# Softmax attentions of a long fused kernel: three PSUM banks for the second score products, and the transposed row maxima and the denominators moved into the banks of the first score products

**Trace summary.** One profiled execution on the slowest core, in us unless ns is written; L12 is line 12 of the kernel. 1 busy time (PEld: TensorE's weight loads), 2 busy tenths in 40 slices (PEclk: granted clock), 3 DMA queues, 4 the chain that ended last, 5 costly groups with the idle time before them and its releaser, 6 DMA issues. The chain is left out here.

```text
span 3880.5 us, 38725 instructions
## 1 busy us (share of the span) xinstructions
PE 2609.7 (67%) x11365; PEld 1661.5 (43%) x11366; DVE 2520.9 (65%) x4807; ACT 1473.8 (38%) x2226; POOL 589.0 (15%) x255
## 2 busy tenths in 40 slices
PE   2888887352433222334799994878778697699678
PEld 2443334230111111112688883555433586344367
DVE  4989885757777888774445552556555455566377
ACT  2444441214667667664222222222135122156321
POOL 0554453000000000000221210111110111200021
PEclk8999898575666566666899997899889798699889
DMA  1000000031000000000111101000041110522011
GB/s 56 13 12 9 13 8 18 16 140 44 22 23 1 22 22 22 22 1 32 49 41 49 49 8 46 1 0 0 8 135 46 33 43 19 183 50 61 18 37 35
DMA packets 46338, 136.43 MB, mean 35 GB/s; under 512 B 8568, under 2 KB 18816, under 8 KB 41600
## 3 DMA queue, kind: packets, MB, share of 16 engines
q1 hardware_dynamic: 46208, 135.01, 11.7%
HBM read 106.28 MB, written 28.31 MB: 35 GB/s over the span
## 5 line engine op out<-in xcount | busy, mean ns | idle before, releaser
L1373 ACT ACTIVATE l1a_over_s<-l1a_sc_s,l1a_ntau_s 128x1024 bf16<-128x1024 f32 x272 | 312.2, 1148 | 149.1 <-DVEq L1401 141.1
L1199 PE MATMUL ps<-ident,l1a_worst_s 128*1 128x128 f32 x8 | 3.0, 370 | 484.4 <-DVEq L1460 484.4
L1692 PE MATMUL ps<-m1e_x_part_s,m1e_up_part_s 128*128 128x512 f32 x1296 | 297.9, 391 | 22.0 <-POOL m1e_up_part_s L1788 15.9
L1254 DVE MAX8 l1a_cand_s<-ps 128x8 f32<-128x128 f32 x1024 | 218.6, 284 | 136.4 <-PE ps L1159 130.4
L1692 PEld LDWEIGHTS ps<-m1e_x_part_s,m1e_up_part_s 128*128 128x128 f32 x1296 | 243.8, 189 | 74.0 <-issue 23.7
L662 POOL TENSOR_TENSOR l0a_prob_sum_s<-l0a_prob_sum_s,l0a_probs_s 128x1024 f32<-128x1024 f32 x96 | 233.3, 2431 | 229.3 <-ACT l0a_probs_s L622 224.4
L622 ACT ACTIVATE l0a_probs_s<-l0a_clipped_s 128x1024 f32<-128x1024 f32 x128 | 135.5, 1058 | 308.6 <-DVE l0a_clipped_s L553 307.6
L1159 PE MATMUL ps<-l1a_ka_s,l1a_qa_s 128*128 128x512 f32 x256 | 146.4, 591 | 109.8 <-ACT l1a_sc_s L1325 89.6
L1325 ACT ACTIVATE l1a_sc_s<-ps 128x512 f32<-128x512 f32 x256 | 153.0, 598 | 171.8 <-DVE l1a_cand_s L1254 171.8
L1199 PEld LDWEIGHTS ps<-ident,l1a_worst_s 128*1 128x1 f32 x8 | 0.6, 79 | 491.2 <-issue 428.4
L948 DVE TENSOR_REDUCE l3a_shift_s<-ps 128x1 f32<-128x1024 f32 x128 | 151.3, 1220 | 86.9 <-PE ps L871 86.6
(11 more groups left out here) (516 smaller groups left out, 5978.3 us busy)
## 6 DMA issues: line engine op xcount, KB each, us to landing
m1ew_up_s<-m_up SPq DMA_DIRECT2D x9, 1536.0 KB, 6.5
l1a_ka_s<-l_k_parts SPq DMA_DIRECT2D x16, 512.0 KB, 7.7
l3a_ka_s<-l_k_parts SPq DMA_DIRECT2D x16, 512.0 KB, 8.2
m1ew_down_s<-m_down SPq DMA_DIRECT2D x9, 768.0 KB, 4.2
l0a_w_s<-l_w SPq DMA_DIRECT2D x16, 384.0 KB, 2.9
m3ew_up_s<-m_up SPq DMA_DIRECT2D x6, 768.0 KB, 4.1
l_v_groups<-l1p_v_all_s SPq DMA_DIRECT2D x2, 2048.0 KB, 7.1
l1a_qa_s<-l_q_parts SPq DMA_DIRECT2D x16, 256.0 KB, 5.9
```

What stands on the lines that cost most here:

```text
L1254: ins = nc.vector.max(T["cand"][:, r, 8 * (c + j * 4):8 * (c + j * 4) + 8], ps[:, f % 2, c * P:(c + 1) * P])
L1373: nc.scalar.activation(T["over"][:, :], T["sc"][:, r, :], ACT.Relu, bias=T["ntau"][:, r:r + 1], accum_out=T["total"][:, r:r + 1]).then_inc ...
L1692: ins = nc.tensor.matmul(ps[:, 2 * (u % 2) + way, :], up_parts[a][:, k, way, c, :], x_parts[b][:, k, half * BANK:(half + 1) * BANK], start ...
```

**Old kernel.**

- median of 3 runs: 3883.99 us (3883.28 to 3884.93)
- the profiled execution's own time: 3882.62 us
- its span in the profile: 3880.5 us
- mean granted TensorE clock over the span: 0.825
- TensorE matmul busy: 2609.7 us (67%)
- VectorE busy: 2520.9 us (65%)
- ScalarE busy: 1473.8 us (38%)
- DMA: 136.43 MB, mean 35 GB/s

**Computes.**

```python
def _attention(src, Wq, bq, Wk, bk, Wv, bv, Wo, bo):          # m2a: T = 512 keys
    q = (src @ Wq + bq).reshape(B, T, NHEAD, HEAD_DIM)
    ...
    scores = jnp.einsum('bqhd,bkhd->bhqk', q, k) * scale
    probs = jax.nn.softmax(scores, axis=-1)
    out = jnp.einsum('bhqk,bkhd->bqhd', probs, v).reshape(B, T, d)
    return out @ Wo + bo

def _L3_xattn_ref(input, memory, Wq, bq, Wk, bk, Wv, bv):      # l3a: 1024 keys
    ...
    logit = jnp.einsum('bhnd,bhmd->bhnm', q, k)
    attn = jax.nn.softmax(logit, axis=-1)
    out = jnp.einsum('bhnm,bhmd->bhnd', attn, v)
```

**Modification.** The second products take turns in three banks (4, 5, 6) instead of two, so each waits for the exponential three before it. The value products move to bank 7. The transposed maxima no longer have a bank of their own: they take one slot in the order of the pairs (banks 0 or 2), behind the second pair of the group after, and VectorE releases that slot after `cut`. The first transpose stands two pairs earlier. The denominators, one matmul per group in the round t = 1 of the group after, become two bursts: six matmuls at t = 0 of the last group and two at the end, each burst in one slot of the pairs. The first reciprocals then follow in the last group, and the three spreads of the reciprocals stand at t = 1, 2, 3 instead of t = 0, 1, 2 there.

```diff
--- before.py
+++ after.py
@@ -789,6 +789,17 @@
     TURN_AT = NC_ - 2
     LOADS = 16 * 5
     HALVES = ((0, 6), (6, 8))
+    VALUES = 7
+
+    def pair_place(i):
+
+        return i + max(0, (i - 2) // PAIRS)
+
+    def turn_place(n):
+
+        return (n + 1) * PAIRS + 2 + n if n < G - 1 else ALL + n
+
+    LAST = ALL + G
     with Stage(nc, name) as s:
         qa = s.sb("qa", [P, BUFS, S, NQ], F32R)
         ka = s.sb("ka", [P, BUFS, S, nk], F32R)
@@ -863,28 +874,29 @@
                         pe.wait_ge(filled, 2 * n + 2)
                     else:
                         pe.wait_ge(shift_cleared, n - BUFS + 1)
-                if i >= 2:
-                    pe.wait_ge(pair_used, i - 1)
+                at = pair_place(i)
+                if at >= 2:
+                    pe.wait_ge(pair_used, at - 1)
                 for half in range(2):
                     r, j = divmod(2 * k + half, NH)
                     h, t = divmod(r, QT)
-                    ins = nc.tensor.matmul(ps[:, 2 * (i % 2) + half, :], qa[:, buf, h, t * P:(t + 1) * P],
+                    ins = nc.tensor.matmul(ps[:, 2 * (at % 2) + half, :], qa[:, buf, h, t * P:(t + 1) * P],
                                            ka[:, buf, h, j * BANK:(j + 1) * BANK], start=True, stop=True)
                 ins.then_inc(pair_made, 1)
 
             def turn(n):
-                pe.wait_ge(pair_used, (n + 1) * PAIRS)
-                if n > 0:
-                    pe.wait_ge(lo_ready, n)
-                nc.tensor.transpose(ps[0:ROWS, 7, 0:P], shift[:, n % 2, :], ident[:, :]).then_inc(shift_turned, 1)
+                at = turn_place(n)
+                pe.wait_ge(pair_used, max(at - 1, pair_place((n + 1) * PAIRS - 1) + 1))
+                nc.tensor.transpose(ps[0:ROWS, 2 * (at % 2), 0:P], shift[:, n % 2, :], ident[:, :]
+                                    ).then_inc(shift_turned, 1)
 
             def second(n, t, h):
                 i, buf = (n * NC_ + t) * S + h, n % BUFS
                 if t == 0 and h == 0:
                     pe.wait_ge(shift_placed, 32 * n + 32)
-                if i >= 2:
-                    pe.wait_ge(exp_done, i - 1)
-                nc.tensor.matmul(ps[:, 4 + i % 2, :], ka[:, buf, h, t * P:(t + 1) * P], qa[:, buf, h, :],
+                if i >= 3:
+                    pe.wait_ge(exp_done, i - 2)
+                nc.tensor.matmul(ps[:, 4 + i % 3, :], ka[:, buf, h, t * P:(t + 1) * P], qa[:, buf, h, :],
                                  start=True, stop=True).then_inc(scored, 1)
 
             def value_products(n, t):
@@ -892,32 +904,36 @@
                 if t == 0 and n > 0:
                     pe.wait_ge(o_copied, n)
                 for h in range(S):
-                    ins = nc.tensor.matmul(ps[32 * h:32 * h + 32, 6, :], v[:, n % BUFS, t, h, :],
+                    ins = nc.tensor.matmul(ps[32 * h:32 * h + 32, VALUES, :], v[:, n % BUFS, t, h, :],
                                            probs[:, t % 2 * S + h, :], start=(t == 0), stop=(t == NC_ - 1))
                 ins.then_inc(pv_done, 1)
 
-            def denominators(n):
-                half = 0 if n < HALVES[0][1] else 1
+            def denominators(half):
                 begin, end = HALVES[half]
-                m, at = 4 * (end - begin), 28 - 4 * (n - begin)
-                pe.wait_ge(o_copied, n + 1)
-                if half == 1 and n == begin:
-                    pe.wait_ge(rden_ready, 1)
-                nc.tensor.matmul(ps[64:64 + m, 7, :], slot_pick[:, at:at + m], o_all[:, n, :],
-                                 start=(n == begin), stop=(n == end - 1)).then_inc(den_made, 1)
+                m, at = 4 * (end - begin), LAST + 4 * half
+                pe.wait_ge(o_copied, end)
+                pe.wait_ge(pair_used, at - 1)
+                for n in range(begin, end):
+                    pick = 28 - 4 * (n - begin)
+                    ins = nc.tensor.matmul(ps[64:64 + m, 2 * (at % 2), :], slot_pick[:, pick:pick + m], o_all[:, n, :],
+                                           start=(n == begin), stop=(n == end - 1))
+                ins.then_inc(den_made, 1)
 
             def spread_pair(i):
                 half = 0 if i < 3 else 1
+                at = LAST + 1 + half + i
                 pe.wait_ge(rden_lo, half + 1)
-                pe.wait_ge(pair_used, ALL + i - 1)
+                pe.wait_ge(pair_used, at - 1)
                 for j in range(2):
-                    ins = nc.tensor.matmul(ps[:, 2 * (i % 2) + j, :], spread[64:128, 2 * i + j - HALVES[half][0], :],
+                    ins = nc.tensor.matmul(ps[:, 2 * (at % 2) + j, :], spread[64:128, 2 * i + j - HALVES[half][0], :],
                                            rden_parts[64:128, :], start=True, stop=True)
                 ins.then_inc(pair_made, 1)
 
-            for i in range(EARLY):
+            for i in range(PAIRS + 2):
                 first_pair(i)
             turn(0)
+            for i in range(PAIRS + 2, EARLY):
+                first_pair(i)
             for n in range(G):
                 for t in range(NC_):
                     for h in range(S):
@@ -925,16 +941,16 @@
                         if h % 2 == 0 and i < ALL:
                             first_pair(i)
                         second(n, t, h)
-                    if t == 1 and n > 0:
-                        denominators(n - 1)
                     if t == TURN_AT and n < G - 1:
                         turn(n + 1)
-                    if n == G - 1 and t < 3:
-                        spread_pair(t)
+                    if n == G - 1 and t == 0:
+                        denominators(0)
+                    if n == G - 1 and 1 <= t <= 3:
+                        spread_pair(t - 1)
                     if t > 0:
                         value_products(n, t - 1)
                 value_products(n, NC_ - 1)
-            denominators(G - 1)
+            denominators(1)
             spread_pair(3)
 
         @block.vector
@@ -944,38 +960,43 @@
                 dve.wait_ge(pair_made, i + 1)
                 if n >= 2 and k == 0:
                     dve.wait_ge(shift_turned, n - 1)
-                rows = 2 // NH
+                rows, at = 2 // NH, pair_place(i)
                 nc.vector.reduce_max(shift[:, n % 2, rows * k:rows * k + rows],
-                                     ps[:, 2 * (i % 2):2 * (i % 2) + 2, :].rearrange("p (r j) n -> p r (j n)", r=rows),
+                                     ps[:, 2 * (at % 2):2 * (at % 2) + 2, :].rearrange("p (r j) n -> p r (j n)", r=rows),
                                      AX.X).then_inc(pair_used, 1)
 
             def cut(n):
                 dve.wait_ge(shift_turned, n + 1)
                 if n > 0:
                     dve.wait_ge(shift_placed, 32 * n)
-                nc.vector.tensor_scalar(minus_hi[:, :], ps[0:ROWS, 7, 0:P], -1.0, None, ALU.mult).then_inc(hi_ready, 1)
+                turned = ps[0:ROWS, 2 * (turn_place(n) % 2), 0:P]
+                nc.vector.tensor_scalar(minus_hi[:, :], turned, -1.0, None, ALU.mult).then_inc(hi_ready, 1)
                 dve.wait_ge(hi_ready, n + 1)
-                nc.vector.scalar_tensor_tensor(minus_lo[:, :], ps[0:ROWS, 7, 0:P], -1.0, minus_hi[:, :].bitcast(F32),
+                nc.vector.scalar_tensor_tensor(minus_lo[:, :], turned, -1.0, minus_hi[:, :].bitcast(F32),
                                                ALU.mult, ALU.subtract).then_inc(lo_ready, 1)
+                dve.wait_ge(lo_ready, n + 1)
+                nc.vector.sem_inc(pair_used, 1)
 
             def reciprocals(half):
                 begin, end = HALVES[half]
                 hi, lo = slice(64, 64 + 4 * (end - begin)), slice(96, 96 + 4 * (end - begin))
-                dve.wait_ge(den_made, end)
+                dve.wait_ge(den_made, half + 1)
                 if half == 0:
                     dve.wait_ge(zeroed, 1)
-                nc.vector.reciprocal(rden[hi, :], ps[hi, 7, :]).then_inc(rden_ready, 1)
+                nc.vector.reciprocal(rden[hi, :], ps[hi, 2 * ((LAST + 4 * half) % 2), :]).then_inc(rden_ready, 1)
                 dve.wait_ge(rden_ready, half + 1)
+                nc.vector.sem_inc(pair_used, 1)
                 nc.vector.tensor_copy(rden_parts[hi, :], rden[hi, :]).then_inc(rden_hi, 1)
                 dve.wait_ge(rden_hi, half + 1)
                 nc.vector.tensor_tensor(rden_parts[lo, :], rden[hi, :], rden_parts[hi, :].bitcast(F32), ALU.subtract
                                         ).then_inc(rden_lo, 1)
 
             def scale_pair(i):
+                at = LAST + 1 + (0 if i < 3 else 1) + i
                 dve.wait_ge(pair_made, ALL + i + 1)
                 for j in range(2):
                     ins = nc.vector.tensor_tensor(o_all[:, 2 * i + j, :], o_all[:, 2 * i + j, :],
-                                                  ps[:, 2 * (i % 2) + j, :], ALU.mult)
+                                                  ps[:, 2 * (at % 2) + j, :], ALU.mult)
                     ins.then_inc(o_done, 1)
```

(4 more changed lines are left out.)

**Predicted.** TensorE's program order, with its wait for exponentials under two banks, was taken to bound both attentions' rounds. About 21 us gained in the long attention and near zero in the short gave 3863 us, range 3855 to 3873.

**Outcome.** New time over old: 0.9952, so close to no change.

The changed kernel takes 3864.26 us (3861.72 to 3866.99, five runs) against 3883.28 us before, the median of five runs now: ratio 0.9952, 95% interval 0.9939 to 0.9965. That is 19.0 us less, 13.6 to 23.7 by the interval. The profiled execution has a span of 3859.7 us at the same mean granted clock, 0.825.

The account below looks back on a forecast made before the run.

Parts of the forecast that it names:

- the main cause: Softmax rounds: with a third bank the fourth second product waits only for the first exponential, pulling everything behind forward about 0.42 us.
- The size of a round: Long attention: a round of 3.56 us becomes 3.15 us.
- The order of steps: In a round, the fourth second product follows its predecessors at once, so the value products and all behind them come sooner.
- The term: Value products, and all behind them, move forward by about 0.42 us in each round.
- The long attention: Gains from rounds and an earlier first turn, less the stall behind the burst: sum 21 us gained.
- the forecast's own terms: Long attention: gains 17.6, about 2, 4 and 0.5 us; denominators even (6.5 against 5.3 and 0.9); about 3.3 lost.
- its ten rounds at 0.45 us: Long attention: ten rounds without first products gain near 0.45 us each, 4 us.
- The burst and the stall: Long attention: six denominator matmuls return in one 5.3 us burst; the first spread's wait for the reciprocal chain loses about 3.3 us.
- The short attention: Round gains in five of eight groups only lengthen load waits; some 7 us gained against about 7.5 lost: near zero.

**Why the prediction came out, and where a step of it did not.**

**The gain, and the main cause.** The forecast was 3863 us; 3864.26 was measured (19.0 us less than before, 13.6 to 23.7). The cause named was the third bank for the second score products: with two banks the fourth second product of a round waits for that round's second exponential, with three only for its first. That is shown. With the third bank alone taken back from the changed kernel, everything else left where the change put it, the kernel took 3895.97 us: the third bank is worth 31.7 us, and the rest of the change, without which that bank is not free, costs 13.0 us against the kernel before. A round of the long attention took 3.56 us before, 3.07 after and 3.57 with the bank taken back.

**The size of a round.** Forecast 3.15 us, measured 3.07. The order of steps was right (the value products start 0.49 us sooner behind the first second product, and the next round follows them). The term was undersized: the forecast moved the value products by 0.42 us, and they moved by 0.49, from 2.00 to 1.51 us behind the round's first second product.

**The long attention.** Forecast 21 us gained, measured 20.8, and that the two agree is in part luck. The first seven groups gained 29.4 us: five of them shrank from 29.15 to 25.0 us each. The third bank accounts for 3.3 us of that, and what left the rounds, the denominators above all, for about 0.85 (a group took 28.3 us with the third bank alone taken back). The last group lost 7.7 us (27.7 to 35.3), and the end 0.9. Laid out by group, the forecast's own terms give about 26.5 us gained in seven groups, 4.5 lost in the last and 0.9 at the end (an estimate; its ten rounds at 0.45 us are 4.5 us, where it wrote 4). Two misses of about 3 us each, one on either side, cancelled.

**The burst and the stall.** Forecast 5.3 us for the six denominator matmuls in the last group and 3.3 us of wait for the reciprocals behind them. In the long attention they took 5.33 and 3.12. What stands behind the wait was put at nothing: TensorE's granted clock was 0.51 in the next 8.3 us, so a round's four value products took 1.93 us instead of 1.06. With the burst one round earlier, where other work covers the reciprocals, the clock stayed at 1.00 in the last group and the kernel took 3853.3 us, 11.0 less. The last group then took 12.0 us less in the long attention and 10.0 in the short one, and the group before it 4.9 more in each; less the wait of 3.1 us, the lower clock cost about 4.0 and 2.0 us, an estimate.

**The short attention.** This is the step that failed, again for the clock. The forecast said that what its rounds gain would only lengthen the wait for the next group's load, so that it ends near zero. It became 4.7 us slower (161.2 to 165.9). The wait did lengthen: TensorE's idle time for it went from 5.6 to 13.5 us in five groups. But at 1.0 to 1.2 us a group the clock had stayed at 1.00, and at 2.6 to 2.7 us it fell to 0.54 to 0.58 for the next 3.7 us in four of the five groups. Those four groups took 16.8 to 17.0 us and the fifth, with the same wait and a clock of 1.00, 15.45; before, a group took 16.07. So four falls cost about 4 x 1.45 = 5.8 us, and without them the short attention would have ended about 1 us faster, close to the forecast (an estimate). Its last group grew from 15.3 to 22.7 us, by the burst, the wait and the clock above. With a fourth operand buffer there, which starts each load a group earlier, a group took 12.66 us at a clock of 1.00 and the kernel 3847.46 us; the same buffer in the kernel before gave 3876.91 us. So the third bank and the moves are worth 29.5 us by the medians (about 27 in the two attentions of the profiles) where the load does not stand in the way, and 19.0 where it does.

The two levels are TensorE's 1.2 and 2.4 GHz. The Trainium skill, page "TensorE: Matmul & The Clock Gate", section "HAM oscillation — how this bites in real kernels", describes the same pattern: a kernel whose matmuls wait for a DMA in every tile, and come back at the lower clock each time. This case's trace agrees, four times in five, at 0.54 to 0.58 in the four stretches. Why the fifth wait of 2.7 us cost no clock, no run here shows.

**The total.** By the same estimates the lower clock behind the waits cost 5.8 + 2.0 + 4.0 us, about 12 us that the forecast did not have. So the agreement of 3864.26 us with 3863 is in part luck. The total came out near the forecast because the groups also gained more than it said, and because 3 us of the difference lie in stages that the change does not touch.

**What does not add up to the last microsecond.** By the profiles the two attentions account for 16.1 us of the 19.0 between the medians; stretches whose code is unchanged differ by up to 8.8 us between profiled executions. The interval of the ratio holds both numbers. Not separated by a run: the first transpose of the maxima standing two pairs earlier (the long attention sent its first maxima 0.5 us sooner, 38.2 to 37.8 us after its first load; the short one 2.3 us sooner, part of it from the load), and the turn's slot among the pairs, which shows 0.2 us of wait for the reduction.

**What to carry to other kernels.**

Count how many producers stand in an in-order stream behind a wait for a bank: one more bank for the short loop moved everything behind it by half a microsecond a round. Before work is taken out of a loop, look at the next wait in the same stream, a load above all: the time saved lands there, and TensorE may come back from the longer wait at half speed (here 1.0 to 1.2 us of idling did not cost the clock; 1.8 to 2.06 us did five times in five and 2.7 us four times in five), so that a saving turns into a loss. A burst whose result passes through a slow chain on another engine belongs at least that chain's length ahead of its reader.

**What the runs showed of the hardware that was not expected.**

- TensorE's clock after a wait for a load: idle 1.0 to 1.2 us, it stayed at 1.00 (five times); idle 2.7 us, it stayed at 1.00 for 1.0 us of matmuls and then fell to 0.54 to 0.58 (four times) or did not fall (once); idle 1.8 to 2.06 us in the kernel with the third bank taken back, it was 0.50 to 0.56 over the 3.4 us behind each wait (five times). So in these runs the longer wait was not the surer one to cost the clock. After the 3.12 us for the reciprocals it was 0.51 over the next 8.3 us, with TensorE busy for 8.26 of them.
- An exponential of 128 x 512 has a duration of 0.60 us in the records, but with three banks four in a row take 2.06 us: one starts every (2.06 - 0.60) / 3 = 0.49 us. With two banks four took 2.27 us: the third started 0.69 us behind the second, since its product had waited for a bank to be freed, and the others 0.50 us behind the one before. The Trainium skill, page "ScalarE: Activation LUTs", section "What ACT_TABLE_LOAD costs", says that activations back to back overlap, by about 93 ns; this trace shows about 110.
